# Attention from each batch's own maxima, with one selection applied at the division, in an eight-core audio tower

**Trace summary.** How to read it: one execution, slowest core, us unless ns; L and a number is a source line. 1 busy time by engine, 2 the same in 40 slices (tenths; PEclk the granted TensorE clock), 3 DMA queues, 4 the chain that set the end, 5 groups by cost and what they waited for, 6 DMA issues and landing times.

```text
span 299.9 us, 4211 instructions; the slowest of 8 cores (294.2 to 299.9 us)
## 1 busy us (share of the span) xinstructions
PE 270.0 (90%) x1456; PEld 183.0 (61%) x1456; DVE 169.4 (56%) x500; ACT 161.5 (54%) x349; POOL 28.0 (9%) x55
## 2 busy tenths in 40 slices
PE   7699999884299997899999899999999999999992
PEld 4354454542154442453464458888879989998991
DVE  1255454787995789858473744674736622541321
ACT  2642334344029585569579585857546565554550
POOL 7050010100000010210011201120100000000000
PEclk9955557795579999989999999999999999999998
DMA  4558900000000000000000004000130050003200
GB/s 106 130 148 293 262 9 0 0 4 0 0 0 0 2 0 2 0 0 3 0 0 2 1 0 88 19 0 2 9 108 3 2 105 13 0 2 35 82 2 13
DMA packets 9819, 10.84 MB, mean 36 GB/s; under 512 B 2068, under 2 KB 6408, under 8 KB 9800
## 3 DMA queue, kind: packets, MB, share of 16 engines
q1 hardware_dynamic: 9800, 10.59, 14.0%
HBM read 10.18 MB, written 0.41 MB: 35 GB/s over the span
## 4 chain that ended last, share of the span: by engine, by line
PE 76%; DVE 11%; ACT 10%; issue 2%; POOL 0%; ACTq 0%; POOLq 0%
PE ps L710 14%; PE ps L724 14%; PE ps L429 6%; PE ps L498 5%; ACT ex L809 4%; PE ps L559 4%; PE ps L609 4%; PE ps L613 4%; PE ps L542 3%; DVE maxes L1009 3%; PE ps L476 3%; PE ps L630 3%; DVE choose_work L1025 2%; DVE top_v L1021 2%; PE ps L451 2%
## 5 line engine op out<-in xcount | busy, mean ns | idle before, releaser
L1009 DVE TENSOR_REDUCE maxes<-ps 125x2 f32<-125x750 f32 x48 | 43.7, 936 | 32.4 <-PE ps L498 32.3
L913 ACT ACTIVATE moe_hidden<-ps,mb 128x188 f32<-128x188 f32 x128 | 45.6, 414 | 27.3 <-PE ps L710 27.0
L710 PE MATMUL ps<-h2nT,mw 128*128 128x188 f32 x256 | 51.5, 325 | 0.0
L724 PE MATMUL ps<-moe_hidden,mw 128*128 128x188 f32 x256 | 50.6, 323 | 0.0
L724 PEld LDWEIGHTS ps<-moe_hidden,mw 128*128 128x128 f32 x256 | 42.2, 190 | 1.3
L809 ACT ACTIVATE ex<-ps 125x750 f32<-125x750 f32 x48 | 36.2, 795 | 12.1 <-PE ps L542 11.5
L710 PEld LDWEIGHTS ps<-h2nT,mw 128*128 128x128 f32 x256 | 41.9, 190 | 0.5 <-issue 0.2
L429 PE MATMUL ps<-ones_f 128*128 128x376 f32 x38 | 22.7, 719 | 11.6 <-DVE choose_work L1025 9.4
L959 POOL TENSOR_TENSOR rstd<-veps,mhalf 94x2 f32<-94x2 f32 (+1 forms) x20 | 15.1, 756 | 183.4 <-DVE veps L1052 183.4
L1218 DVE TENSOR_TENSOR gated<-ps,gate_bc 128x188 f32<-128x188 f32 x28 | 9.9, 353 | 26.9 <-PE ps L724 26.8
L559 PE MATMUL ps<-ex,v 125*32 125x375 f32 x192 | 20.2, 494 | 0.0
(11 more groups left out here) (179 smaller groups left out, 394.7 us busy)
## 6 DMA issues: line engine op xcount, KB each, us to landing
mw<-in_W SPq DMA_DIRECT2D x1, 2048.0 KB
gate_bc<-gate_scratch SPq DMA_DIRECT2D x4, 376.0 KB, 6.0
gate_bc<-gate_scratch SPq DMA_DIRECT2D x4, 282.0 KB, 5.5
x<-in_x SPq DMA_DIRECT2D x4, 187.5 KB
w<-in_ffn_w SPq DMA_DIRECT2D x2, 256.0 KB, 4.8
mask_rows_loaded<-in_consts SPq DMA_DIRECT2D x1, 384.0 KB, 6.1
gate_bc<-gate_scratch SPq DMA_DIRECT2D x4, 94.0 KB, 4.7
out<-h SPq DMA_DIRECT2D x4, 94.0 KB
```

The lines of the kernel that those rows point to most:

```text
L710: last = mm(ps[:, ring_bank(done), NB * k:NB * k + NB], mw1[:, e, 128 * f:128 * f + 128], h2nT[b][:], start=True, stop=True)
L724: last = mm(ps[:, output_bank(b, e), 0:NB], mw2[:, e, f, :], mh[e % 2][:, f, :], start=(f == 0), stop=(f == NF - 1))
L913: fn(mh[e % 2][:, f, :], ps[:, ring_bank(2 * done + half), NB * k:NB * k + NB], ACT.Relu, bias=mb1[:, NF * e + f:NF * e + f + 1]).then_inc ...
L1009: vv.tensor_reduce(maxes[0:TP, t, b, 2 * p:2 * p + 2], ps[0:TP, bank:bank + 2, 0:N], AX.X, ALU.max).then_inc(A["maxed"], 1)
```

**Starting point.**

| | before |
|---|---|
| median of the runs | 303.26 us |
| span of the profiled execution (slowest core) | 299.9 us |
| TensorE busy | 270.0 us (90%) |
| VectorE / ScalarE / GpSimd busy | 169.4 / 161.5 / 28.0 us |
| expert matmuls, lines 710 and 724 | 51.5 and 50.6 us, 256 instructions each |
| matmuls of ones, line 429 | 22.7 us, 38 instructions |
| choice, lines 1021 and 1025 (both groups of batches) | 11.8 and 11.5 us, 22 instructions each |
| mask into Q, line 1068 | 8 instructions, mean 934 ns |

**Reference program.**

```python
q, k, v = (jnp.moveaxis(qkv, (2, 3), (0, 2))[i] for i in range(3))
scores = jnp.einsum('bhnd,bhmd->bhnm', q, k) * scale
M = jnp.max(scores, axis=-1) - jnp.mean(scores, axis=-1)
_, top_idx = jax.lax.top_k(M, n_top)
row_sel = jnp.zeros((B, H, N), bool).at[bidx, hidx, top_idx].set(True)
attn = jax.nn.softmax(jnp.where(row_sel[..., None], scores, -1000000000.0), axis=-1)
out = jnp.einsum('bhnm,bhmd->bhnd', attn, v)
x = _layernorm(x + out.transpose(0, 2, 1, 3).reshape(B, N, C) @ out_w + out_b, n1_g, n1_b)
...
x = _layernorm(x + gelu(x @ ffn_w1 + ffn_b1) @ ffn_w2 + ffn_b2, n2_g, n2_b)
...
h = h + _L0_attn_ref(_layernorm(h, axis=-1), ...)
h = h + _L0_ffn_ref(_layernorm(h, axis=-1), ...)
```

**Change tried.**

- The maxima are taken one head at a time (96 reductions of 375 columns in place of 48 of 750), out of a ring of three banks (0 to 2).
- After the maxima of a batch, TensorE turns them, ScalarE writes them negated into a small tile, and 8 DMAs put them into the shift rows of that batch's stacks. The exponentials use these as the softmax shift for all 375 queries, chosen or not; nothing of attention up to the products with V waits for the choice.
- There is one choice for all four batches, on 32 rows. Its result is turned by TensorE and multiplied into the reciprocal of the sums. Queries left out get the mean of the values times the output weights by a further matmul into the output projection (`fill`).
- The query times mask products on VectorE, the mask broadcasts on TensorE and the loaded mask rows go.
- The stacking matmuls contract over all 128 rows with a selection matrix per pair, in place of 32 rows, and all pairs go through banks 6 and 7. K is centred after its projection by a bias.
- Matmuls of ones are 128 columns wide and have bank 5 to themselves; 232 of them stand in TensorE's order before the first experts (beside 6 at the start, 376 wide).
- One new order for all engines. In it TensorE runs t0 (attention of batch 0) from within s1 on, and t1 to t3 during and after the choice; the first words of k0 and k1 stand before t3; m0 begins after all 232 of the ones. A table load is put ahead for the third batch too.

```diff
--- before.py
+++ after.py
...
-CHOICES = ((0, 3), (3, B))
-CHOICE_OF = [k for k, (first, end) in enumerate(CHOICES) for _ in range(first, end)]
-MROW = max(end - first for first, end in CHOICES) * H
...
+SCORE_RING = (0, 1, 2)
+TURNED_BANKS = (3, 4)
+STACK_BANKS = (6, 7)
+VALUE_BANK = 6
+TURN_BANK = 7
+DIVIDE_BANKS = (7, 0)
+REST_BANKS = (1, 2, 3, 4)
+HIDDEN_RING = (5, 6, 0)
+OUT_BANKS = (7, 1)
+ONES_BANK = 5
...
+ONES = 232
...
-    "a0 a0 a0 a0 a0 a0 s0 s0 a0 s0 a0 s0 s0 a1 s0 s0 a1 a1 s0 a1 s0 a1 s0 a1 s0 s0 s1 a1 s1 s1 s1 a2 s1 a1 s1 s1 a2 "
...
+            def shift(b):
+                sp.wait_ge(S["neg"], b + 1)
+                for p in range(HP):
+                    for j in range(2):
+                        sp.dma_start(stack_of(b, p, 0)[HALF * j + SHIFT:HALF * j + SHIFT + 1, 0:N].bitcast(F32),
+                                     neg[b % 2][2 * p + j:2 * p + j + 1, 0:N].bitcast(F32)).then_inc(shifts[b], 16)
+                yield
...
-            def keep_warm(bank, n=1):
+            def keep_warm(bank, columns, n=1):
 
                 for _ in range(n):
-                    mm(ps[:, bank, 0:NE], ones_f[:, 0:128], ones_f[:], start=True, stop=True)
+                    mm(ps[:, bank, 0:columns], ones_f[:, 0:128], ones_f[:, 0:columns], start=True, stop=True)
 
             pe.wait_ge(s_ones, 1)
-            keep_warm(7, WARM)
+            keep_warm(ONES_BANK, NE, WARM)
+
+            def ones(_):
+                for _ in range(ONES):
+                    keep_warm(ONES_BANK, 128)
+                    yield
...
-                for p0 in (0, 2):
+                for p in range(HP):
+                    if b == 0:
+                        pe.wait_ge(s_sel, p + 1)
                     pe.wait_ge(A["q_lo"], b + 1)
                     pe.wait_ge(A["k_lo"], b + 1)
-                    if p0:
-                        pe.wait_ge(A["stack"], HP * b + 2)
+                    if p:
+                        pe.wait_ge(A["stack"], HP * b + p)
                     for k, n in enumerate("qk"):
                         for part in range(2):
-                            for p in (p0, p0 + 1):
-                                rows = slice(2 * DK * p, 2 * DK * p + 2 * DK)
-                                last = mm(ps[:, 4 + 2 * (p % 2) + k, 0:NE], sel[rows, 2 * k + part, :], parts[n][part][rows, :],
-                                          start=(part == 0), stop=(part == 1))
-                                if k and part:
...
+            def ring_free(n):
+                n -= len(SCORE_RING)
+                if n >= 0:
+                    done, unit = divmod(n, UNIT)
+                    if unit == QUERIES:
+                        pe.wait_ge(S["neg"], done + 1)
+                    else:
+                        pe.wait_ge(A["maxed"], QUERIES * done + unit + 1)
+
             def scores(b):
-                for unit in range(UNITS):
-                    n = UNITS * b + unit
-                    if readers_of_scores(n):
-                        pe.wait_ge(A["maxed"], readers_of_scores(n))
-                    p, t = divmod(unit, NT)
+                for unit in range(0, QUERIES, 2):
+                    n = UNIT * b + unit
+                    p, t, _ = head_of(unit)
+                    ring_free(n)
+                    ring_free(n + 1)
                     pe.wait_ge(A["stack"], HP * b + p + 1)
-                    if b < CHOICES[0][1] and unit in WARM_UNITS:
-                        keep_warm(score_banks(n))
                     for j in range(2):
                         rows = slice(HALF * j, HALF * j + K3)
-                        last = mm(ps[0:TP, score_banks(n) + j, 0:NE], stack_of(b, p, 0)[rows, TP * t:TP * t + TP],
-                                  stack_of(b, p, 1)[rows, :], start=True, stop=True)
-                    last.then_inc(A["scores"], 1)
+                        mm(ps[0:TP, score_bank(n + j), 0:NE], stack_of(b, p, 0)[rows, TP * t:TP * t + TP],
+                           stack_of(b, p, 1)[rows, :], start=True, stop=True).then_inc(A["scores"], 1)
                     yield
 
-            def choose(g):
-                first, end = CHOICES[g]
-                pe.wait_ge(A["maxed"], UNITS * end)
+            def shift(b):
+                n = UNIT * b + QUERIES
+                ring_free(n)
+                pe.wait_ge(A["maxed"], QUERIES * (b + 1))
                 for t in range(NT):
-                    last = tr(ps[0:H * (end - first), choice_bank(g), TP * t:TP * t + TP],
-                              maxes[0:TP, t, first:end, :].rearrange("p b h -> p (b h)"), ident[0:TP, 0:TP])
+                    last = tr(ps[0:H, score_bank(n), TP * t:TP * t + TP], maxes[0:TP, t, b, :], ident[0:TP, 0:TP])
+                last.then_inc(S["turned"], 1)
+                yield
+
+            def choose(_):
+                pe.wait_ge(F["out_lo"], 1)
+                pe.wait_ge(A["maxed"], QUERIES * B)
+                for t in range(NT):
+                    last = tr(ps[0:HEADS, TURN_BANK, TP * t:TP * t + TP],
+                              maxes[0:TP, t, :, :].rearrange("p b h -> p (b h)"), ident[0:TP, 0:TP])
                 last.then_inc(T["turned"], 1)
                 yield
-                for r in range(ROUNDS):
-                    if g == 0 and r >= ROUNDS - WARM_ROUNDS:
-                        pe.wait_ge(T["chain"], 2 * r)
-                        keep_warm(1)
-                    yield
+                pe.wait_ge(T["left_out"], 2)
+                for t in range(NT):
+                    last = tr(ps[0:TP, TURN_BANK, HEADS * t:HEADS * t + HEADS],
+                              left_out[0:HEADS, TP * t:TP * t + TP].bitcast(F32), ident[0:HEADS, 0:HEADS])
+                last.then_inc(T["left_turned"], 1)
+                yield
...
-                        pe.wait_ge(W["exp"], UNITS * b - 1 + half)
-                    else:
-                        pe.wait_ge(s_msel, 1)
-                        pe.wait_ge(A["stack"], HP * B)
-                        pe.wait_ge(A["v"], B)
-                    for k in range(2):
-                        last = mm(ps[:, turned_banks(half) + k, 0:NE], msel[:, HP * (b - CHOICES[CHOICE_OF[b]][0]) + 2 * half + k, :], mask[CHOICE_OF[b]][:],
-                                  start=True, stop=True)
-                    last.then_inc(W["bc"], 1)
-
-                def T_(u):
-                    n = UNITS * b + u
-                    j, k = divmod(u, 2)
+                def turned(unit):
+                    q, rest_of = divmod(unit, NT * QH)
+                    t, i = divmod(rest_of, QH)
+                    pe.wait_ge(shifts[b], 16 * H)
+                    if PAIRS * b + unit // 2:
+                        pe.wait_ge(W["exp"], PAIRS * b + unit // 2)
+                    for j in range(2):
+                        rows = slice(HALF * j, HALF * j + SHIFT + 1)
+                        last = mm(ps[0:TP, TURNED_BANKS[j], 0:NE], stack_of(b, 2 * q + i // 2, 1)[rows, TP * t:TP * t + TP],
+                                  stack_of(b, 2 * q + i // 2, 0)[rows, :], start=True, stop=True)
+                    last.then_inc(W["st"], 1)
+
+                def values(j):
                     q, t = divmod(j, NT)
-                    if u < 2 or q:
-                        pe.wait_ge(W["masked"], 2 * b + 1 + (q or u))
-                    if u >= 2:
-                        pe.wait_ge(W["exp"], n - 1)
-                    for i in range(2):
-                        rows = slice(HALF * i, HALF * i + SHIFT + 1)
-                        last = mm(ps[0:TP, turned_banks(u) + i, 0:NE], stack_of(b, 2 * q + k, 1)[rows, TP * t:TP * t + TP],
-                                  stack_of(b, 2 * q + k, 0)[rows, :], start=True, stop=True)
-                    last.then_inc(W["st"], 1)
-
...
+            def divide(b):
+                bank = divide_bank(b)
+                narrow = ident.rearrange("p (h d) -> p h d", h=QH)[:, :, 0:1 + DK]
+                pe.wait_ge(T["chosen"], 1)
+                pe.wait_ge(S["neg"], B)
+                if b >= 2:
+                    pe.wait_ge(W["r1"], b - 1)
+                pe.wait_ge(W["av_out"], QUADS * (b + 1))
+                for q in range(QUADS):
                     for t in range(NT):
-                        last = tr(ps[0:TP, av_bank(b, q), C * t:C * t + C], av[q][:, TP * t:TP * t + TP], ident)
-                    last.then_inc(W["av_turned"], 1)
-
...
+                        at = (NT * q + t) * QH * (1 + DK)
+                        last = mm(ps[0:TP, bank, at:at + QH * (1 + DK)], av[b][q][:, TP * t:TP * t + TP], narrow, start=True, stop=True)
+                last.then_inc(W["av_turned"], 1)
+                yield
+                pe.wait_ge(W["divided"], b + 1)
+                for t in range(NT):
+                    last = tr(ps[:, bank, TP * t:TP * t + TP], xo[0:TP, t, :], ident[0:TP, 0:TP])
+                last.then_inc(W["o_turned"], 1)
+                yield
+                if b == 0:
+                    pe.wait_ge(F["rows"], 2)
```

(173 more changed lines are left out.)

394 lines of the change are left out of this document (177 added, 217 removed), and 84 rows, old and new, of tables (ORDERS, W).

**Estimate beforehand.** TensorE's order ahead of the experts was taken as the bound: 50 us of ones, 95 to 100 us of real matmuls and the start make about 152 us, 29 us earlier than 181.41; predicted 272 us, range 256 to 290 us.

**Outcome.** Slower: a run takes 9.6% more time than it did.

The kernel after took 333.75 us (median of 4 runs, 330.88 to 340.48) and the kernel before, run beside it, 303.41 us: the ratio is 1.0962 with a 95% interval of 1.0892 to 1.1033. It is slower by 30 us, where 31 us faster was forecast. In one of the four executions, 340.48 us, two cores had a clock of 0.94 and 0.95 where the other six had 0.97 and more, and the ratio is of the other three.

The account below looks back on a forecast made before the run.

Parts of the forecast that it names:

- The clock: TensorE ahead of the experts: dense ones and whole-array stacking were supposed to hold the clock near full.
- The way to the other side: TensorE: half clock until about 90 us, 232 ones cost double, waits for shift rows' DMAs, 309 us; slower had chance 0.09.
- The maxima: VectorE ahead of the choice: 96 half-size maxima at some 0.55 us, about 53 us for 43.7; choice ends near 86 us.
- The price of the ones: TensorE ahead of the experts: about 0.215 us a matmul of 128 columns, 232 of them 50 us, against 22.7 us.
- The real matmuls and the idle time: TensorE ahead of the experts: real matmuls make an estimated 95 to 100 us, waits included.
- the tighter bound: TensorE's order ahead of the experts: ones, real matmuls and the start put the first expert at about 152 us.
- The looser bound: From choice to experts: division and the tower of batch 0 need some 50 us more, so experts could start near 138 us.
- The hole behind the choice: Between last maximum and masked Q: the 17 us hole leaves attention's path, as exponentials run during scores and choice.
- Behind the experts' start: From the experts' start at 181.41 us: 118.5 us of saturated TensorE at full clock, left as it is.

**Why the prediction was wrong.**

**The outcome and its main cause.** The change cost 30 us (333.75 for 303.41 us), all of it ahead of the experts, whose first matmul came at 211.4 us in place of 177.5 us. The main cause is the matmuls of ones that TensorE has to work off in its fixed order. TensorE sets the time there: it was busy for 201.3 of those 211.4 us. It spent 82.5 us on ones in place of 22.7 us, and 25.9 us came back from the other matmuls and from filled waits. On the chain of waits the ones rose from 6% to 18% of the span, from some 18 to some 60 us. Two changes to the kernel bear this out. With 140 of the 232 ones kept, evenly spread, the two executions that kept the clock best took 323.42 and 324.10 us, where all 232 had 333.75 us. With the engines' orders written anew, all 232 ones gave 324.85 us and spans of 321 to 323 us, and 95 ones gave spans of 309 to 312 us on the cores that kept their clock.

The ones can't simply go either. With all 232 left out the clock was 0.50 from 122 to 170 us and the time was 355.84 us; with 95 in the new order at least one core of each execution lost the clock, and the time was 328.98 us. So they buy the clock at about its worth. By the median span of the cores, the kernel before took 299 us, the kernel after 326 us, and the new order with 95 ones 310 us on the four cores that kept their clock. So the order and the ones account for some 16 of these 27 us where the clock holds; the other 11 us were not taken apart.

**The one selection: a part of it, of a size that no run shows.** The tower of batch 0 can't start before the selection over all four batches, and its first step came at 148.6 us in place of 110.5 us. Put alone into the kernel before, one selection in place of two made 341.72 us out of 303.65 us (ratio 1.124). But there attention itself stands behind the selection, which it doesn't in the kernel after, so these 38 us can't be carried over. That the wait for the selection is what makes so many ones necessary is argued and not shown: with only the first 115 ones left out, those ahead of attention of batch 1, the clock was 0.50 from 20 to 120 us and the time 350.54 us, so they are needed during projections and scores as well.

**The clock: right.** The prediction supposed near full clock. It was 0.96 over the stretch ahead of the experts (0.84 before), 0.63 from 16 to 34 us and 0.99 and more from there, but for 0.93 between 50 and 75 us. The way to the other side that it named, half clock until 90 us and 309 us, did not come about; the time went to the other side without it. Nor had the kernel before been at half clock until 90 us, as that way supposed: it had 0.50 from 16 to 34 us, 0.66 from 34 to 60 us and 0.70 from 60 to 88 us. The Trainium skill, TensorE: Matmul & The Clock Gate, Part 1, says that a TensorE left idle runs at 1.2 GHz, half its full 2.4 GHz. The trace agrees on the level: with one selection put into the kernel before, the clock was 0.50 from 85 to 107 us, where TensorE was busy for 8.15 of 22 us. It was 0.50 as well on a TensorE that was far from idle: from 122 to 170 us without the ones, busy for 40.16 of 48 us.

**The maxima: right in size, wrong in when.** 96 maxima at some 0.55 us, about 53 us, was the forecast; 543 ns each and 48.1 us were measured. But the selection was put near 86 us by adding those 53 us as if VectorE were never starved. It was idle 39.3 us ahead of them for scores, because the fixed order of TensorE put ones and attention of batch 0 between the scores; the last maximum started at 109.5 us and the last round of the selection ended at 126.2 us. With other orders for the same steps the last maximum started at 87.4 us and the selection ended at 104.0 us, still 18 us behind the forecast, and VectorE was still idle 27.0 us ahead of the maxima; the kernel took 324.85 us. So 22 us of that delay are the order, and they are worth 9 us of the time.

**The price of the ones: mis-sized.** A matmul of ones was taken at 0.215 us, by its 128 columns at the pace of the experts' 188, and 232 of them at 50 us. Ten instructions, five such matmuls, took 1.31 us on the chain, 0.26 us each, and with the time in which TensorE went over to them and back the 232 were busy 75.7 us, 0.33 us each. That is their price where they stand in the way; where they fill a wait they cost nothing, and 137 fewer with the clock held saved 12 us, 0.09 us each. The Trainium skill, TensorE: Matmul & The Clock Gate, Back-to-back issue gap, says that the spacing of matmuls with their weight loads is set by both of them, and that a rule by columns alone gives too little at small widths. The trace agrees: 131 ns for an instruction of 128 columns, where 188 columns took 158 ns and columns alone would have given 108 ns.

**The real matmuls and the idle time: mis-sized.** That TensorE's order is the tighter bound was right; its sum was not. The prediction put an estimated 95 to 100 us of real matmuls, waits included, ahead of the experts. It was 118.8 us of matmuls and 10.1 us idle, 129 us. With the ones that makes 211.4 us where 152 us were forecast, 59 us missed. Some 28 us are ones (82.5 us where about 54 us for the 232 and the start were counted) and some 31 us are real matmuls and waits; with each matmul counted from its start to the next one's, 18 and 42 us. This is the step that failed: it was an estimate without a row for most of its terms, and it decided the sign. The kernel before alone gives more, since its 130.7 us of real matmuls at a clock of 0.84 make some 110 us at full clock (an estimate), before any wait. The looser bound missed as well: some 50 us were put between the selection and the experts, and it was 85 us, from 126.2 to 211.4 us, on a TensorE that was never free.

**The hole behind the choice: gone, and of no use.** The 17 us between the last maximum and the masked Q did leave attention's path, as forecast. But the same selection then held the division, and the tower is behind the division. The selection's result even waited 7.27 us for TensorE to turn it. Exponentials that start at 51.2 us in place of 88.9 us ended at 193.3 us in place of 176.8 us, since a pair of heads took 1.6 to 1.7 us and more with one pair of banks and the ones between. With two pairs of banks for batches 1 to 3 and the early ones alone the ratio was 1.0900, against 1.1205 with one pair: some 9 us, part of which may be the higher clock of that run.

**Behind the experts' start: right.** 118.5 us was forecast to stay, counted from 181.41 us, where the chain of waits reaches the experts; in the kernel after the chain reaches them at 211.59 us, with 120.2 us to go.

**What to carry to other kernels.**

Taking a dependence off one stage gains little if the next stage keeps it: before a selection is made once for all batches, look at what else waits for it (here the tower, 38 us later) and at what the engines do until then. In a fixed order a filler is real work: count its measured time a block against the wait it is put into, and weigh the sum against what the clock and the filled waits return (59.8 us against 25.9 us here). When a prediction adds up an engine's work ahead of a stage, take every term from rows; the term that was estimated here decided the sign. And when a trace's busy time is split between groups of matmuls, look at how much they overlap: the same matmuls read 10 us apart here.

**What the runs showed of the hardware that was not expected.**

- The same program kept the clock on some cores and lost it on others: with the new order and 95 ones, in one execution, four cores ran at 0.991 to 0.998 and four at 0.938 to 0.944, 309 to 312 us against 322 to 324 us. Which cores lost it changed from one execution to the next. These two stretches are the same kernel in the same execution, core 3 and then core 7:

```profile
60.00:80.00 20.00, 17.85 (x99) 10.18 (x97) 14.38 (x30) 9.68 (x16) 0.00 (x0) 1.00 0.01 2
```

```profile
60.00:80.00 20.00, 19.84 (x58) 11.19 (x57) 9.03 (x18) 8.04 (x14) 1.00 (x1) 0.50 0.01 1
```

  The core at half clock is the busier one by the profile and did 58 instructions where the other did 99: a busy share says nothing of work done unless the clock stands beside it.

- The 8 short row DMAs that carry a batch's shift rows were issued one after the other from 42.91 us on and held SyncE 6.70 us, 0.84 us each, and TensorE, which had attention of batch 0 next in its order, stood idle for 4.05 us until they had landed.
